# Routing of a mixture of experts: logits from raw tokens with centred router weights, slots over 1024 tokens

## The diff under test

The router weights are centred once: a product with a matrix of 1/512 gives each column's mean, which is subtracted (`wc`). Since the centred columns add up to zero, a token's mean drops out of its logits, and raw tokens are turned; the normalised copy `xn` is gone. The logits come out transposed, 32 experts of one tile on each quarter of the partitions, with `wc` as the loaded weights and 128 tokens moving; ScalarE copies that square and one more transpose turns it back. The choice is taken from unscaled logits; only the differences to the maximum are multiplied by 1/std ahead of the exponential. Choice, gates, positions, slots and scatters work on windows of two groups (1024 tokens), in 8 rounds instead of 16, and the order of the bodies on each engine is new. The buffers for tokens are 6 and 5 instead of 4. Both routing stages use the code; `attn` is the second one.

```diff
+TR = 2 * TJ
+NR = NG // 2
...
-    NX = 4
+    NX = 5 if attn else 6
...
+        mean_of = sb("mean_of", [P, P])
+        wc = sb("wc", [P, KD, E])
...
             def normalise(r):
                 par = r % 2
                 dve.wait_ge(s_std, r + 1)
                 dve.wait_ge(s_mv, TJ * (r + 1))
-                nc.vector.reciprocal(rstd[:, :], std[:, :]).then_inc(s_rstd, 1)
+                js = slice(par * TJ, (par + 1) * TJ)
+                inv = rstd[r // 2 % 2][:, js]
+                nc.vector.reciprocal(inv, std[:, :]).then_inc(s_rstd, 1)
                 nc.vector.tensor_scalar(stdh[:, :], std[:, :], 0.5, None, ALU.add).then_inc(s_stdh, 1)
                 dve.wait_ge(s_rstd, r + 1)
-                dve.wait_ge(s_tp, past(TJ * r - TJ))
-                for j in range(TJ):
-                    nc.vector.tensor_scalar(xn[par][:, j, :], x[r % NX][:, j, :], mv[:, j, 0:1], rstd[:, j:j + 1],
-                                            ALU.subtract, ALU.mult).then_inc(s_xn, 1)
                 dve.wait_ge(s_stdh, r + 1)
                 dve.wait_ge(s_base, past(TJ * (r - 1)))
...
+            def choose(w):
+
+                dve.wait_ge(s_logits, 2 * (w + 1))
+                for j in range(TR):
                     nc.vector.max(top[:, j, :], logits[:, j, :]).then_inc(s_top, 1)
-                dve.wait_ge(s_top, 2 * TJ * r + TJ)
-                for j in range(TJ):
+                dve.wait_ge(s_top, 2 * TR * w + TR)
+                for j in range(TR):
                     nc.vector.max_index(topi[:, j, :], top[:, j, :], logits[:, j, :]).then_inc(s_top, 1)
                 nc.vector.tensor_tensor(out=shifted[:, :, :], in0=logits[:, :, :],
-                                        in1=top[:, :, 0:1].broadcast_to([P, TJ, E]),
+                                        in1=top[:, :, 0:1].broadcast_to([P, TR, E]),
                                         op=ALU.subtract).then_inc(s_shifted, 1)
-                dve.wait_ge(s_top, 2 * TJ * (r + 1))
-                dve.wait_ge(s_shifted, r + 1)
-                pick.start(dve, r)
+                dve.wait_ge(s_top, 2 * TR * (w + 1))
+                dve.wait_ge(s_shifted, w + 1)
+                dve.wait_ge(s_rstd, 2 * (w + 1))
+                nc.vector.tensor_tensor(out=shifted[:, :, :], in0=shifted[:, :, :],
+                                        in1=rstd[w % 2][:, :].unsqueeze(2).broadcast_to([P, TR, E]),
+                                        op=ALU.mult).then_inc(s_scaled, 1)
+                pick.start(dve, w)
...
+                    dve.wait_ge(s_cols, 1)
+                    nc.vector.tensor_tensor(out=wc[:, :, :], in0=wr_sb[:, :, :],
+                                            in1=posp[:, 0:1, :].broadcast_to([P, KD, E]),
+                                            op=ALU.subtract).then_inc(s_wc, 1)
                     dve.wait_ge(s_const, 16 * n_const)
                     nc.vector.tensor_copy(tri[:, :], trif[:, :]).then_inc(s_setup, 1)
-            for r in range(NG):
-                if attn and r + 1 < NG:
-                    normalise(r + 1)
-                choose(r)
-                if attn:
-                    gates(r)
-                    if r + 2 < NG:
-                        bias(r + 2)
-                        measure(r + 2, (0, 1))
-                    slots(r)
-                    if r + 2 < NG:
-                        measure(r + 2, (2, 3))
-                else:
-                    if r + 2 < NG:
-                        measure(r + 2, (0, 1))
-                    gates(r)
-                    if r + 2 < NG:
-                        measure(r + 2, (2, 3))
-                    slots(r)
-                    if r + 2 < NG:
-                        normalise(r + 2)
+            if attn:
+                for r in range(NG):
+                    w = r // 2
+                    if r + 1 < NG:
+                        normalise(r + 1)
+                    if r % 2 == 0:
+                        if r + 2 < NG:
+                            bias(r + 2)
+                            measure(r + 2, (0, 1))
+                        if r + 3 < NG:
+                            bias(r + 3)
+                        if r + 2 < NG:
+                            measure(r + 2, (2, 3))
+                    else:
+                        if r + 2 < NG:
+                            measure(r + 2, (0,))
+                        choose(w)
+                        if r + 2 < NG:
+                            measure(r + 2, (1,))
+                        gates(w)
+                        if r + 2 < NG:
+                            measure(r + 2, (2,))
+                        slots(w)
+                        if r + 2 < NG:
+                            measure(r + 2, (3,))
+            else:
+                measure(2, range(TJ))
+                normalise(2)
+                for w in range(NR):
+                    r = 2 * w + 3
+                    choose(w)
+                    if r < NG:
+                        measure(r, range(TJ))
+                    gates(w)
+                    if r < NG:
+                        normalise(r)
+                    if r + 1 < NG:
+                        measure(r + 1, range(TJ))
+                    slots(w)
+                    if r + 1 < NG:
+                        normalise(r + 1)
...
+            def copy_turned(r):
+                u = (TJ + 1) * r + TJ
+                act.wait_ge(s_tp, u + 1)
+                act.wait_ge(s_logits, past(r - 1))
+                nc.scalar.activation(turned[r % 2][:, :], tp[u % 2][:, 0, :], ACT.Copy).then_inc(s_xnT, 1)
...
             norm(0)
             norm(1)
             copies(0, range(TJ))
-            bases(0, range(TJ))
-            for r in range(NG):
-                exps(r)
-                if r + 1 < NG:
-                    copies(r + 1, (0, 1))
-                    bases(r + 1, (0, 1))
-                if r + 2 < NG and not attn:
-                    norm(r + 2)
-                if r + 1 < NG:
-                    copies(r + 1, (2, 3))
-                    bases(r + 1, (2, 3))
-                if r + 2 < NG and attn:
-                    norm(r + 2)
+            if attn:
+                bases(0, range(TJ))
+                for r in range(NG):
+                    copy_turned(r)
+                    if r + 1 < NG:
+                        copies(r + 1, (0, 1))
+                        bases(r + 1, (0, 1))
+                    if r % 2 == 1:
+                        exps(r // 2)
+                    if r + 1 < NG:
+                        copies(r + 1, (2, 3))
+                        bases(r + 1, (2, 3))
+                    if r + 2 < NG:
+                        norm(r + 2)
+            else:
+                norm(2)
+                copy_turned(0)
+                bases(0, range(TJ))
+                copies(1, range(TJ))
+                copy_turned(1)
+                bases(1, range(TJ))
+                for w in range(NR):
+                    r = 2 * w + 2
+                    if r < NG:
+                        copies(r, range(TJ))
+                    exps(w)
+                    if r < NG:
+                        copy_turned(r)
+                        norm(r + 1)
+                        bases(r, range(TJ))
+                        copies(r + 1, range(TJ))
+                        copy_turned(r + 1)
+                    if r + 2 < NG:
+                        norm(r + 2)
+                    if r < NG:
+                        bases(r + 1, range(TJ))
...
             def turn(r, j):
-                n = TJ * r + j
-                pe.wait_ge(s_xn, n + 1)
-                pe.wait_ge(s_xnT, past(n - 1))
+                u = (TJ + 1) * r + j
+                if attn:
+                    pe.wait_ge(s_x2, TJ * r + j + 1)
+                else:
+                    pe.wait_ge(s_x[r % NX], 16 * (r // NX + 1))
+                pe.wait_ge(s_xnT, past(u - 1))
                 for k in range(KD):
-                    last = nc.tensor.transpose(tp[j % 2][:, k, :], xn[r % 2][:, j, k * P:(k + 1) * P], ident[:, :])
+                    last = nc.tensor.transpose(tp[u % 2][:, k, :], x[r % NX][:, j, k * P:(k + 1) * P], ident[:, :])
                 last.then_inc(s_tp, 1)
 
-            def products(r, j):
-                pe.wait_ge(s_xnT, TJ * r + j + 1)
-                pe.wait_ge(s_shifted, r)
-                pe.wait_ge(s_top, 2 * TJ * r)
+            def products(r):
+
+                u = (TJ + 1) * r + TJ
+                pe.wait_ge(s_xnT, u)
+                pe.wait_ge(s_wc, 1)
                 for k in range(KD):
-                    last = nc.tensor.matmul(logits[:, j, :], xnT[j % 2][:, k, :], wr_sb[:, k, :],
-                                            start=k == 0, stop=k == KD - 1)
-                last.then_inc(s_logits, 1)
-
-            def positions(r):
+                    for j in range(TJ):
+                        last = nc.tensor.matmul(tp[u % 2][j * E:(j + 1) * E, 0, :], wc[:, k, :], xnT[r % 2][j][:, k, :],
```

(195 more changed lines are left out.)

26 lines of the change are left out of this document (12 added, 14 removed).

## The computation

```python
# x: 8 x 1024 tokens of 512 numbers; T = 8192 tokens, E = 32 experts, C = 320 slots each
x = x + 0.5 * ffn(layernorm(x), ...)        # first routing stage, then experts
x = x + attention(layernorm(x), ...)        # queries, keys, values; attention
x = x + 0.5 * ffn(layernorm(x), ...)        # second routing stage, then experts

def ffn(xt, w_router, w_gate, w_up, w_down):
    logits = xt @ w_router
    probs = softmax(logits)
    top1 = argmax(probs)
    gate = probs[top1]
    pos = cumsum(one_hot(top1))[top1] - 1   # the token's place in its expert's line
    accepted = pos < C
    slot = where(accepted, top1 * C + pos, E * C)
    buf = zeros(E * C + 1, 512).at[slot].set(xt)
    y = silu(buf @ w_gate) * (buf @ w_up) @ w_down      # expert by expert
    return xt + where(accepted, y[slot] * gate, 0)
```

## The kernel as it stood

| what | us |
|---|---|
| median of 3 runs | 4401.25 (4400.39 to 4401.7) |
| the profiled execution, its span | 4402.51, 4400.7 |
| first routing stage, last scatter issued at | 215.04 |
| second routing stage, first projection to last scatter issued | 3335.50 to 3640.47 |
| busy in 120 to 240 us: PE, DVE, ACT of 120 us | 81.51, 83.67, 63.99 |
| busy in 3400 to 3500 us: PE, DVE, ACT of 100 us | 99.94, 89.67, 47.12 |

### One profiled run, no edit

One profiled execution on the slowest core, in us unless ns is written; L12 is line 12 of the kernel. 1 busy time (PEld: TensorE's weight loads), 2 busy tenths in 40 slices (PEclk: granted clock), 3 DMA queues, 4 the chain that ended last, 5 costly groups with the idle time before them and its releaser, 6 DMA issues. The chain is left out here.

```text
span 4400.7 us, 70025 instructions
## 1 busy us (share of the span) xinstructions
PE 4159.0 (95%) x25024; PEld 2782.9 (63%) x25024; DVE 3046.6 (69%) x4367; ACT 2129.1 (48%) x3603; POOL 2419.8 (55%) x1498
## 2 busy tenths in 40 slices
PE   7789999989999949999999999999996997999999
PEld 7779988877888823333333333333335886889988
DVE  7767777757666647777777777777744886777776
ACT  5533333322222217767777777777772443333332
POOL 2334443325555537878888888878881223344432
PEclk9999999999999969999999999999997998999999
DMA  5455555545555554555555665556535755555553
GB/s 177 134 207 194 191 178 176 182 143 170 179 177 178 167 131 107 130 134 135 137 126 133 136 137 130 127 133 139 136 77 202 252 181 194 182 185 191 190 178 113
DMA packets 494043, 700.93 MB, mean 159 GB/s; under 512 B 218396, under 2 KB 220720, under 8 KB 493728
## 3 DMA queue, kind: packets, MB, share of 16 engines
q1 hardware_dynamic: 460960, 629.66, 50.3%
q0 software_dynamic: 30720, 66.62, 4.0%
q10 hardware_dynamic: 2048, 0.53, 0.1%
HBM read 519.09 MB, written 194.58 MB: 162 GB/s over the span
## 5 line engine op out<-in xcount | busy, mean ns | idle before, releaser
L1614 DVE TENSOR_REDUCE att_big<-att_mx 128x2 f32<-128x2048 f32 x512 | 1174.2, 2293 | 509.0 <-PE att_mx L1650 509.0
L1519 POOL TENSOR_TENSOR att_pairsum<-att_p,att_p 128x1024 f32<-128x1024 f32 x512 | 1207.5, 2379 | 339.9 <-PE att_oz L1690 225.4
L1556 ACT ACTIVATE att_p<-att_st 128x512 f32<-128x512 f32 x2048 | 1082.7, 600 | 369.7 <-PE att_st L1669 363.3
L1669 PE MATMUL att_st<-att_q,att_k 128*128 128x512 f32 x2048 | 737.1, 449 | 17.7 <-ACT att_p L1556 15.3
L1669 PEld LDWEIGHTS att_st<-att_q,att_k 128*128 128x128 f32 x2048 | 336.4, 188 | 613.6 <-ACT att_p L1556 379.3
L1679 PE MATMUL att_oz<-att_p,att_v 128*32 128x512 f32 x4096 | 520.5, 603 | 0.0
L800 DVE TENSOR_TENSOR e_w<-e_raw,e_w 128x2048 fp32r<-128x2048 f32 x192 | 438.9, 2286 | 41.5 <-ACT e_w L795 41.5
L819 ACT ACTIVATE e_sg<-e_gp 128x320 f32<-128x320 f32 x256 | 112.1, 438 | 731.7 <-PE e_up L182 731.7
L795 ACT ACTIVATE e_w<-e_raw 128x2048 fp32r<-128x2048 f32 x192 | 367.0, 1912 | 42.4 <-DMA e_raw<-in_w_gate 37.0
L356 POOL DMA_INDIRECT table<-r_pay,r_slot_i x128 | 126.0, 984 | 405.0 <-DVE r_pay L513 375.5
L769 POOL DMA_INDIRECT x<-e_xg,e_meta x64 | 102.6, 1604 | 409.3 <-DVE e_xg L862 399.5
(11 more groups left out here) (151 smaller groups left out, 8105.9 us busy)
## 6 DMA issues: line engine op xcount, KB each, us to landing
e_raw<-in_w_gate SPq DMA_DIRECT2D x64, 1024.0 KB, 8.8
e_raw<-in_w_up SPq DMA_DIRECT2D x64, 1024.0 KB, 11.1
e_raw<-in_w_down SPq DMA_DIRECT2D x64, 1024.0 KB
att_q<-q SPq DMA_DIRECT2D x192, 256.0 KB, 5.5
att_k<-k SPq DMA_DIRECT2D x192, 256.0 KB, 7.3
att_mq<-q SPq DMA_DIRECT2D x128, 256.0 KB, 3.9
r_ao<-ao SPq DMA_DIRECT2D x32, 1024.0 KB, 9.9
r_x<-in_x SPq DMA_DIRECT2D x16, 1024.0 KB, 8.2
```

The lines of the kernel that those rows point to most:

```text
L1519: nc.gpsimd.tensor_tensor(out=pairsum[h][g][:, :], in0=pr[h][2 * g][:, :], in1=pr[h][2 * g + 1][:, :], op=ALU.add).then_inc(s_add, 1)
L1556: nc.scalar.activation(pr[h][kt][:, half(c)], st[u % NB][:, :], ACT.Exp, scale=SCALE).then_inc(s_exp, 1)
L1614: nc.vector.tensor_reduce(out=big[p % 2][:, :, qt], in_=mx[:, :, :, :].rearrange("p h c k -> p h (c k)"), axis=AX.X, op=ALU.max).then_inc( ...
L1669: nc.tensor.matmul(st[u % NB][:, :], kst[b][:, h, kt * P:(kt + 1) * P], qst[b][:, h, half(c)], start=True, stop=True).then_inc(s_st, 1)
```

## A guess before measuring

The prediction took ScalarE to bound the first routing stage after the change and TensorE the second; 29 and 32 us saved, start and end cancelling, make 61 us and a forecast of 4340 us, 4300 to 4376 in 8 of 10 cases.

## Measured

New time over old: 0.9837, so faster.

The changed kernel took 4328.63 us (median of 4 runs, 4326.06 to 4333.99), against 4401.26 us for the kernel before in the same session: ratio 0.9837, 95% interval 0.982 to 0.9854. The profiled execution took 4326.06 us, its span is 4324.3 us. The forecast was 4340 us in 4300 to 4376 us.

The account below looks back on a forecast made before the run.

Parts of the forecast that it names:

- The second stage is bound by TensorE, so logits count there one to one: Second routing stage: TensorE is busy all the time; its work falls by 2.4 less 0.4, 2 x 16 = 32 us.
- VectorE stays below TensorE there: Second routing stage: VectorE stays below TensorE after the change, with 2.1 us of normalising a group taken off it.
- The first stage becomes bound by ScalarE: First routing stage: ScalarE becomes the limit, with 7.5 us of work a group, 9.8 with its queue's waits.
- ScalarE takes 9.8 us a group in the first stage where a group took 11.6, so 1.8 x 16 = 29 us are saved: First routing stage: a group falls from 11.6 to 9.8 us at ScalarE's pace, saving 29 us.
- Starting without normalising gains 5 us, the last window's eight scatters and longer choice lose as much: Routing's start and end: no normalising gains some 5 us; the last window's eight scatters and longer choice lose as much.
- The way to the other side, that quarters don't overlap and logits cost as much as before, 4415 us: Logits' fp32 products don't overlap; first stage grows about 1 us a group, 4415 us; chance of slower 0.04.

## Afterwards

### Why the prediction was right, and where its sum was off

The main cause: the change relieves TensorE and VectorE in the two routing stages at the same time, and VectorE had been close behind TensorE, which set the pace. Before, TensorE was busy 99.9 of 100 us in the second stage, and in the first 88.3, nearly all the rest in waits for the choice; VectorE was busy 89.7 and 85.8. Logits with the router's 32 columns as weights, four tiles on four column quarters, cost TensorE 1.09 us a group in the second stage instead of 3.9 and 1.6 instead of 7.2 in the first; raw tokens take normalising off VectorE, and windows of 1024 tokens take half its small operations and half of ScalarE's table loads. Each part alone is worth little: the products on quarters put alone into the kernel before gained 18.8 us, raw tokens alone lost 5 us, and both together, still with windows of 512 tokens, gained 54 us. The windows gave 18 us more. The whole is 73 us, 4401.3 to 4328.6 us. The kernel with both together also has 5 and 6 buffers for tokens instead of 4, and the bodies on each engine stand in another order than before; neither was run alone. In the profiles no engine waited for a token load after a stage's first ones, so the buffers are not seen to count; for the order nothing settles it.

- *The second stage is bound by TensorE, so logits count there one to one.* Right. TensorE was busy 99.9 of 100 us before and 99.2 after, and the stage shrank from 319.6 to 287.9 us; the prediction had 32 us. With the quarters' products issued tile by tile, so that neighbours fall on the same quarter, logits cost 2.5 us and the stage grew by 19.5 us. The exactness is partly luck: logits fell to 1.09 us a group where the prediction had about 1.5, so that up to the last choice the stage gained 39.4 us, 2.5 a group instead of 2, and its longer end gave 7.7 back.
- *VectorE stays below TensorE there.* Right only because normalising is gone: with the products on quarters alone in the kernel before, VectorE was busy 91.8 of 100 us, TensorE waited 9.6 us in 100 for normalised tokens and the stage took 302.6 us. The prediction named this relief but put no price on it.
- *The first stage becomes bound by ScalarE.* Right. From 40 to 140 us TensorE waited 37.2 us for ScalarE's copies and VectorE 15.2 us for its standard deviations, and one more activation of 0.73 to 0.80 us a group on ScalarE made the stage 14.9 us longer. ScalarE worked 77.1 of these 100 us; it waited nearly all the rest for TensorE, so the pace is that of a loop through both.
- *ScalarE takes 9.8 us a group in the first stage where a group took 11.6, so 1.8 x 16 = 29 us are saved.* This term was mis-sized. From choice to choice a group took 11.88 us before and 8.82 after, 3.06 x 16 = 49 us. In four windows from 66.28 to 136.96 us ScalarE had 6.9 us of work a group, where the prediction summed 7.5 although activations in a row overlap (the copy at 112.69 us starts before the residuals that began at 109.88 and took 2.91 us have ended), and 1.9 us of waits, where the sum left 2.3.
- *Starting without normalising gains 5 us, the last window's eight scatters and longer choice lose as much.* Of the gain 2 us are seen in the first stage: the first 1024 tokens were chosen 8.2 us sooner (30.36 instead of 38.56 us), and two groups at the new pace make 6.1 of that. The loss was too small: from the last choice to the next stage 13.2 us became 20.9 in both stages, 15.4 us in all. So the first stage's 43.5 us are 49 of pace and 2 at the start less 7.7 at the end. Too small a gain in both stages' pace and too small a loss at their ends offset each other in part, and the forecast was 11 us too high.
- *The way to the other side, that quarters don't overlap and logits cost as much as before, 4415 us.* With the products issued tile by tile the kernel took 4375.4 us, still 25 us faster than the 4400.6 us of the kernel before beside it: with router and tokens swapped, logits fall from 3.9 to 2.5 us a group in the second stage even so, and the order that changes quarter with each product takes them from 2.5 to 1.09. The Trainium skill, "TensorEngine Tiling (Array Packing)", section Performance Considerations, names this very form for a moving side of 32 columns, a swap with fourfold column tiling, and its Overview allows up to a factor of 4. The trace agrees in kind: the whole made a factor of 3.6, the order alone 2.3.

What raw tokens alone lost is explained for the first stage: their multiplication by 1/std lengthened the way from the logits to the positions, and TensorE's wait there grew from 1.4 to 1.7 us a group. What the order of the bodies is worth stays open.

### What to carry to other kernels

Where two engines of a stage are both over 80% busy, price a change by the second engine's load, too: relief of one shows only up to the other's pace, and two edits that are worth -5 and 18.8 us alone were worth 54 together here. Taking load off an engine does not help if the same edit lengthens a chain at whose end the slowest engine waits. After a relief look for the in-order queue that now goes around the loop, here ScalarE's, and count its waits along with its work. A larger window halves the small operations but lengthens the end of each stage, where nothing overlaps: here 7.7 us each time.

### What the runs showed of the hardware that was not expected

- Order alone decides what products on column quarters cost: with the same 32 recorded products a group in the second stage, neighbours on different quarters took 1.09 us and neighbours on the same quarter 2.5 us. By the profile, whose ends of products are modelled, a single one took 276 ns in either order, so products overlap in both, and more of them where neighbours change quarter. Neighbours on the same quarter also add to the same output; which of the two holds them back is not separated.
- The granted clock did not tell TensorE's pace in the first stage. Before the change its row shows 1.00 (2.4 GHz) from 40 to 140 us, yet a load of 128 columns cost 0.225 us there and 0.121 us in the second stage, at 1.00 as well. After the change, with TensorE busy 60 of these 100 us, the row shows 0.74, between the two levels, and the same 32 products of a group took 1.08 us at 106.6 us of the span and 1.92 us at 115.6.
- A change of activation table cost ScalarE its load of 1283 ns and no more: the exponential began as the load ended. The Trainium skill, "ScalarE: Activation LUTs", section What ACT_TABLE_LOAD costs, gives the same 1283 ns and some 1380 ns of drain besides. The trace agrees with the load and shows no such drain: in the changed kernel a copy ended at 106.46 us, the load ran from 106.48, and the exponential started at 107.78.
